# A gated delta-rule attention layer with experts: corner matmuls in the block inverse, halo and copies moved off VectorE, and decayed K folded through T once a chunk

## What was changed

The scan's step y and the add r + y are gone. Instead decayed K is transposed (turn_f, copy_ft), multiplied by T once for each chunk (w_, copy_w), and u is accumulated from two matmuls in PSUM: T times R, and that product times the state. In levels 5 and 6 of the inverse, and of the L half's key products, matmuls are cut to the nonzero corners (8 of 32x32 at level 5, 4 of 64x64 at level 6). The convolution's first three columns, nine small VectorE operations a head, become a product on GpSimd and two small VectorE operations for each of three convolutions. A copy of the weights (w_top) and one step of the softplus (f_w) go from VectorE to ScalarE, one subtraction of it is joined with another. The written orders of all engines are new.

```diff
+        def corners():
+
+            return [(slice(HALF * j, HALF * j + HALF // 2), slice(HALF * j + HALF // 2, HALF * (j + 1))) for j in range(2)]
...
+            def halo_mul(n, x):
+
+                if x == QF:
+                    pool.wait_ge(tail_q, n + 1)
+                else:
+                    pool.wait_ge(tap_done, cv(n, {KF: KL, VF: VL}[x]))
+                wait(pool, conv_done, cv(n - 1, x))
+                if n == 0:
+                    pool.wait_ge(s_nt, 2)
+                at = "qkv".index(CONVS[x][0])
+                moved = tail[:, at, 0:HALO].unsqueeze(1)
+                moved = bass.AP(moved.tensor, moved.offset, [moved.ap[0], [1, HALO], [1, HALO]])
+                nc.gpsimd.tensor_tensor(hprod[:, at], moved, bcast(convw[:, at, n, 0:HALO].unsqueeze(2), [P, HALO, HALO]), ALU.mult
...
+            def w_top(m):
+
+                act.wait_ge(w_loaded, 16 * (m + 1))
+
+                wait(act, proj_done, cv(m - 2, VF))
+                wait(act, g_proj, m - 1)
...
+            def f_w(n, s):
+                act.wait_ge(f_exp, half(n, s))
+                wait(act, d_done, half(n, s) - 1)
...
+            @of_head(0)
+            def copy_ft(h, s):
+                act.wait_ge(f_mm[s], turned_f(h))
+                nc.scalar.copy(FT[:, s], quad(LV[s])).then_inc(f_done[s], 1)
+
+            @of_head(0)
+            def copy_w(p, s):
+                act.wait_ge(f_mm[s], folded(p))
+                nc.scalar.copy(decayed(p, s)[:, 0], quad((ZB if p == H - 1 else TI)[s])).then_inc(f_done[s], 1)
 
...
                     end = back == HALO
-                    if s == F:
-                        if back > 1:
-                            dve.wait_ge(halo_step, HALO * (3 * n + (QF, KF, VF).index(x)) + back - 1)
-                        nc.vector.scalar_tensor_tensor(dst[:, 0:back], tail[:, at, HALO - back:], w, dst[:, 0:back],
+                    if s == F and back == 1:
+                        done = 3 * n + (QF, KF, VF).index(x)
+                        dve.wait_ge(halo_prod, done + 1)
+                        nc.vector.tensor_reduce(halo[:, at], hprod[:, at].rearrange("p i j -> p j i"), mybir.AxisListType.X, ALU.add
+                                                ).then_inc(halo_step, 1)
+                        dve.wait_ge(halo_step, 2 * done + 1)
+                        nc.vector.scalar_tensor_tensor(dst[:, 0:HALO], src[:, 0:HALO], convw[:, at, n, HALO:TAPS], halo[:, at],
                                                        ALU.mult, ALU.add).then_inc(halo_step, 1)
+                        dve.wait_ge(halo_step, 2 * done + 2)
                     nc.vector.scalar_tensor_tensor(dst[:, back:], src[:, 0:TH - back], w, dst[:, back:], ALU.mult, ALU.add
                                                    ).then_inc(conv_done if end else conv_step, 1)
 
...
-                dve.wait_ge(f_exp, half(n, s))
-                wait(dve, d_done, half(n, s) - 1)
-                nc.vector.tensor_scalar(fsp[:, 3], fsp[:, 1], 1.0, 1.0, ALU.add, ALU.subtract).then_inc(f_w1, 1)
                 dve.wait_ge(f_w1, half(n, s))
-                nc.vector.tensor_tensor(fsp[:, 3], fsp[:, 1], fsp[:, 3], ALU.subtract).then_inc(f_sub, 1)
...
-            def add_r(p, g):
-
-                if g:
-                    dve.wait_ge(y_mm(p), yc(p, g))
-                    r = R[:, p % 2, g // C, g % C]
-                    y_ps, _, _ = scan_ps(p)
-                    nc.vector.tensor_tensor(r, r, y_ps, ALU.add).then_inc(r_done(p), 1)
-
...
+                if s == L and l == LEVELS - 1:
+                    for b in range(C):
+                        ins = mm(quad(LV[L])[0:HALF, b, HALF:], KR[:, h % 2, L, b, 0:HALF], decayed(h, L)[:, 0, b, HALF:])
+                elif s == L and l == LEVELS - 2:
+                    for b in range(C):
+                        for own, other in corners():
+                            ins = mm(quad(LV[L])[own, b, other], KR[:, h % 2, L, b, own], decayed(h, L)[:, 0, b, other])
                 for b in range(C):
                     if s == L:
-                        ins = mm(quad(LV[L])[:, b], KR[:, h % 2, L, b], decayed(h, L)[:, 0, b])
+                        if l < LEVELS - 2:
+                            ins = mm(quad(LV[L])[:, b], KR[:, h % 2, L, b], decayed(h, L)[:, 0, b])
                     else:
...
-                    ins = mm(quad(TI[s])[:, b], NT[:, s, l - LOW, b], TM[:, s, b])
+                    if l == LOW:
+                        ins = mm(quad(TI[s])[:, b], NT[:, s, l - LOW, b], TM[:, s, b])
+                    elif l == LEVELS - 2:
+                        for own, other in corners():
+                            ins = mm(quad(TI[s])[other, b, own], NT[own, s, l - LOW, b, other], TM[own, s, b, own])
+                    else:
+                        ins = mm(quad(TI[s])[HALF:, b, 0:HALF], NT[0:HALF, s, l - LOW, b, HALF:], TM[0:HALF, s, b, 0:HALF])
...
-                        ins = mm(narrow(TI[s])[:, b], TT[:, h % 2, s, b], XL[:, s, b])
+                        if l == LOW:
+                            ins = mm(narrow(TI[s])[:, b], TT[:, h % 2, s, b], XL[:, s, b])
+                        else:
+                            for j, (own, other) in enumerate(corners()):
+                                at = slice(HALF // 2 * j, HALF // 2 * (j + 1))
+                                ins = mm(narrow(TI[s])[other, b, at], TT[other, h % 2, s, b, other], XL[other, s, b, at])
...
             @of_head(0)
-            def y_(p, g):
-
-                if g:
-                    pe.wait_ge(s_done(p), sc(p, g - 1))
-                    y_ps, _, _ = scan_ps(p)
-                    mm(y_ps, decayed(p, g // C)[:, 0, g % C], state_after(p, g - 1)).then_inc(y_mm(p), 1)
+            def turn_f(h, s):
+
+                pe.wait_ge(krt_done[s], h + 1)
+                wait(pe, f_done[s], folded(h - 1))
+                for b in range(C):
+                    ins = nc.tensor.transpose(quad(LV[s])[:, b], decayed(h, s)[:, 0, b], ident[:])
+                ins.then_inc(f_mm[s], 1)
+
+            @of_head(0)
+            def w_(p, s):
+
+                pe.wait_ge(f_done[s], turned_f(p))
+                if p == H - 1:
+                    pe.wait_ge(z_up[s], up_tt(LEVELS - 1))
+                else:
+                    pe.wait_ge(tt_copied[s], hi(p, LEVELS - 1))
+                to = quad((ZB if p == H - 1 else TI)[s])
+                for b in range(C):
+                    ins = mm(to[:, b], FT[:, s, b], TT[:, p % 2, s, b])
+                ins.then_inc(f_mm[s], 1)
 
             @of_head(0)
             def u_(p, g):
                 if g == 0:
 
                     if p == H - 1:
-                        pe.wait_ge(krt_done[L], H)
+                        for s in (L, F):
+                            pe.wait_ge(f_done[s], turned_f(p))
                     else:
                         wait(pe, g_done, p)
                 else:
-                    pe.wait_ge(r_done(p), yc(p, g))
+                    pe.wait_ge(s_done(p), sc(p, g - 1))
                 if g % C == 0:
                     pe.wait_ge(r_init, half(p, g // C))
-                    if p == H - 1:
-                        pe.wait_ge(z_up[g // C], up_tt(LEVELS - 1))
-                    else:
-                        pe.wait_ge(tt_copied[g // C], hi(p, LEVELS - 1))
-                _, u_ps, _ = scan_ps(p)
-                mm(u_ps, TT[:, p % 2, g // C, g % C], R[:, p % 2, g // C, g % C]).then_inc(u_mm(p), 1)
+                    pe.wait_ge(f_done[g // C], folded(p))
+                u_ps, _ = scan_ps(p)
+                ins = mm(u_ps, TT[:, p % 2, g // C, g % C], R[:, p % 2, g // C, g % C], start=True, stop=(g == 0))
+                if g:
+                    ins = mm(u_ps, decayed(p, g // C)[:, 0, g % C], state_after(p, g - 1), start=False, stop=True)
+                ins.then_inc(u_mm(p), 1)
...
```

More of the change, by code:

```diff
@@ L116, in build @@
         pre = sb("pre", [P, 2, TH])
-        tail = sb("tail", [P, 3, HALO])
+        tail = sb("tail", [P, 3, 2 * HALO])
+        hprod = sb("hprod", [P, 3, HALO, HALO])
+        halo = sb("halo", [P, 3, HALO])
         sq = sb("sq", [P, C, P])
@@ L676, in z_clear @@
             @of_head(0)
[L677 to L684, removed]
+            def z_clear(h, l):
+                if l == 0:
+                    pool.wait_ge(silu_done, cv(h, VF))
+                    nc.gpsimd.memset(pre[:], 0.0).then_inc(z_zero, 1)
+                elif l == 1:
+                    for s in (L, F):
+                        pool.wait_ge(low_out[s], 16 * h)
+                    nc.gpsimd.memset(NTlo, 0.0).then_inc(z_zero, 1)
+                else:
+                    pool.wait_ge(d_done, half(h, F))
+                    pool.wait_ge(sums_done, h + 1)
+                    nc.gpsimd.memset(fsp[:], 0.0).then_inc(z_zero, 1)
             @of_head(0)
@@ L703, in _ @@
                 m, n, o = h + 2, h + 1, h - 2
-                level(0, h, L)
+                halo_mul(n, QF)
+                pair_blocks(1, h, L)
```

(181 more changed lines are left out.)

570 lines of the change are left out of this document (246 added, 324 removed).

## The computation

```python
q = _short_conv(x @ q_w, q_conv_w)          # 4 taps in time, then silu; the same for k and v
gk = -exp(A_log)[:, None] * softplus(g + dt_bias)
beta = sigmoid(x @ b_w)
def step(S, inp):                           # per head, S is 128 x 128
    q_t, k_t, v_t, g_t, b_t = inp
    S = S * exp(g_t)[..., None]
    err = v_t - einsum('bhk,bhkv->bhv', k_t, S)
    S = S + b_t[..., None, None] * (k_t[..., None] * err[..., None, :])
    return S, einsum('bhk,bhkv->bhv', q_t, S)
```

## Baseline

| what | before |
|---|---|
| median of 3 runs | 1086.82 us (1080.04 to 1089.67) |
| profiled execution | 1077.97 us, span of the slowest core 1075.7 us |
| TensorE (PE) busy | 960.1 us, 89% |
| VectorE (DVE) busy | 804.7 us, 75% |
| GpSimd (POOL) busy | 737.0 us, 69% |
| ScalarE (ACT) busy | 593.7 us, 55% |
| chain that ended last | PE 58%, DVE 23%, issue 9%, DMA 5%, ACT 3%, POOL 1% |
| 512-column ScalarE activation (pre from a) | mean 688 ns |

### Profiler output for the unedited kernel

The page is one execution under the profiler, slowest core; times in us unless marked ns, Lnnn a source line. Parts: engine busy times, 40 slices in busy tenths (PEclk is TensorE's granted clock), DMA queues, the critical chain, the costliest instruction groups (busy, mean ns, idle before and its releaser), DMA issues.

```text
span 1075.7 us, 20822 instructions; the slowest of 8 cores (1053.8 to 1075.7 us)
## 1 busy us (share of the span) xinstructions
PE 960.1 (89%) x6752; PEld 856.7 (80%) x6752; DVE 804.7 (75%) x1918; ACT 593.7 (55%) x1340; POOL 737.0 (69%) x999
## 2 busy tenths in 40 slices
PE   5475797989999999999999999999999999997995
PEld 3364686979787978898989898989888989996884
DVE  5548385878778787878787878786979686444998
ACT  2846374657566666666656566666666662123330
POOL 4387576777767877787878787878787877423341
PEclk9688798999999999999999999999999999998998
DMA  3101504030312112121212121212121211031110
GB/s 115 51 17 27 60 24 64 22 70 21 41 42 54 40 24 60 36 56 35 58 34 60 32 61 35 58 32 61 30 64 29 45 26 48 2 110 58 59 30 20
DMA packets 121370, 48.75 MB, mean 45 GB/s; under 512 B 65456, under 2 KB 116656, under 8 KB 121264
## 3 DMA queue, kind: packets, MB, share of 16 engines
q1 hardware_dynamic: 121264, 47.42, 19.6%
HBM read 35.94 MB, written 11.46 MB: 44 GB/s over the span
## 4 chain that ended last, share of the span: by engine, by line
PE 58%; DVE 23%; issue 9%; DMA 5%; ACT 3%; POOL 1%; SPq 0%; DVEq 0%; POOLq 0%; ACTq 0%
PE a L1790 17%; PE ch L1790 11%; PE tiF L1790 7%; PE lvL L1790 6%; PE lvF L1790 6%; PE tiL L1790 5%; DVE pre L1169 5%; DVE pre L1167 3%; DVE NTK L1239 3%; DMA TT<-scr_TT 2%; PE a L1883 2%; DMA scr_T<-bT 1%; DVE TT L1212 1%; DVE tiF L1380 1%; DVE acc L1458 1%
## 5 line engine op out<-in xcount | busy, mean ns | idle before, releaser
L670 POOL TENSOR_TENSOR NTK<-NTK,PB 128x256 f32<-128x256 f32 x192 | 125.7, 655 | 127.3 <-issue 72.6
L1169 DVE SCALAR_TENSOR_TENSOR pre<-a,const,pre 128x511 f32<-128x511 f32 (+2 forms) x240 | 175.5, 736 | 2.1 <-ACT pre L826 1.4
L1790 PE MATMUL lvF<-FF,NTK 128*128 128x128 f32 x896 | 122.4, 280 | 6.3 <-POOL FF L673 3.5
L1790 PE MATMUL lvL<-FL,NTK 128*128 128x128 f32 x896 | 120.0, 277 | 4.4 <-POOL FL L673 2.3
L1790 PEld LDWEIGHTS lvF<-FF,NTK 128*128 128x128 f32 x896 | 114.7, 195 | 10.4 <-POOL FF L673 4.2
L1790 PEld LDWEIGHTS lvL<-FL,NTK 128*128 128x128 f32 x896 | 110.1, 194 | 5.8 <-POOL FL L673 3.0
L673 POOL TENSOR_TENSOR FF<-FF,PB 128x512 f32<-128x512 f32 x96 | 107.8, 1123 | 0.0
L1167 DVE SCALAR_TENSOR_TENSOR pre<-tail,const,pre 128x1 f32<-128x1 f32 x144 | 91.2, 633 | 14.8 <-ACT pre L826 14.0
L1790 PE MATMUL a<-xh,whh 128*128 128x512 f32 (+1 forms) x192 | 80.4, 419 | 9.7 <-DVE pre L1169 9.4
L962 ACT COPY U<-ch 128x128 f32<-128x128 f32 x120 | 31.9, 266 | 97.3 <-PE ch L1790 96.7
L1790 PE MATMUL a<-xh,whl 128*128 128x512 f32 (+1 forms) x192 | 73.7, 384 | 0.0
(11 more groups left out here) (373 smaller groups left out, 2845.9 us busy)
## 6 DMA issues: line engine op xcount, KB each, us to landing
wh<-in_heads SPq DMA_DIRECT2D x16, 512.0 KB, 7.6
scr_A<-NTK SPq DMA_DIRECT2D x30, 256.0 KB, 2.3
TM<-scr_T SPq DMA_DIRECT2D x15, 512.0 KB, 4.1
TT<-scr_TT SPq DMA_DIRECT2D x15, 512.0 KB, 5.5
fsp<-in_experts SPq DMA_DIRECT2D x6, 384.0 KB, 3.4
ow<-in_o_w SPq DMA_DIRECT2D x16, 128.0 KB, 3.8
wh<-in_experts SPq DMA_DIRECT2D x3, 384.0 KB, 3.2
R<-in_xT SPq DMA_DIRECT2D x2, 512.0 KB, 8.0
```

The costliest lines, as they stand in the source:

```text
L670: nc.gpsimd.tensor_tensor(kl, kl, bcast(pl[:, :, 1:2], [P, C * HALF // n, n]), ALU.mult)
L1169: nc.vector.scalar_tensor_tensor(dst[:, back:], src[:, 0:TH - back], w, dst[:, back:], ALU.mult, ALU.add).then_inc(conv_done if end else c ...
L1790: return nc.tensor.matmul(o, l, r, start=start, stop=stop)
```

## A guess before measuring

No engine was full alone; TensorE and VectorE led the head loop in turn. VectorE's 4 to 5 us less TensorE's 1.5 to 2 gave 40 us over 15 heads, plus 5 in the last: 1087 to 1042 us, range 1010 to 1076.

## On the chip

The kernel now needs 4.3% less time.

The kernel takes 1038.61 us at the median (1037.36 to 1041.6, 4 runs) against 1086.92 us before (1080.04 to 1089.67, 4 runs): a ratio of 0.9569, 95% interval 0.9519 to 0.9618, so 4.3% faster. The profiled execution took 1037.53 us, with a span of 1035.8 us on its slowest core.

The account below looks back on a forecast made before the run.

Parts of the forecast that it names:

- 2.7 us was forecast: Loop over heads: net saving of about 2.7 us a head, 40 us over 15 heads.
- the leading reason: Loop over heads: TensorE and VectorE lead in turn, VectorE about 23% of the chain; lightening VectorE's stretches saves time.
- how much of VectorE's work counts: Loop over heads: VectorE loses about 7.5 us of 44 a head, of which perhaps 4 to 5 us count.
- the scan's adds: Scan, in stretches led by VectorE: seven adds of 0.284 us go, 2.0 us a head.
- level 5 as neither gain nor loss: Level 5 corner matmuls on TensorE: instruction count doubles, taken as a wash.
- the case that it loses: Slower rival: TensorE limits, level 5 corners cost 76 ns each, fold's copies delay scan; 1100 us; slower by over 1%: 0.09.
- The fold costs 2.7 us: TensorE, per head: eight added transposes (0.44 us per four) and eight 128x128 matmuls (0.92 us per four), 2.7 us.
- grow by 1.5 to 2 us: TensorE, per head: net growth of 1.5 to 2 us from the fold's work less the level 6 corner savings.
- a saving of their own: Level 6 corner matmuls on TensorE: save about 0.3 us in each of three places.
- the fold as a saving by its own steps: Scan: each step loses one matmul, one add and two handovers, about 0.6 us; TensorE gains 2.7 us a head.
- 5 us in the last head: Last head's scan, taken as exposed: 5 us saved there.

## Afterwards

### Why the prediction was right in time, and which of its steps were not

The time came out at 1038.6 us where 1042 us was forecast, in the range of 1010 to 1076 us. A pass of the loop got 2.8 us shorter where 2.7 us was forecast. Direction and size were right; that the number came so close is luck, as the terms of the sum were off on both sides and cancelled.

**Main cause: VectorE's relief and the corner matmuls together.** The relief is the halo products on GpSimd and the weight copy and the softplus step on ScalarE. With these two parts alone added to the kernel before, without the fold and in the old order, the kernel took 1046.03 us against 1078.14 us, a ratio of 0.9729 (0.9665 to 0.9792): about two thirds of the 4.3%. In the new order the same two parts take the ratio from 0.9854 to 0.9569, which is 2.9%. How the two share it depends on the order. In the old one nearly all is the relief's: alone it gave 1057.13 us against 1081.49 us, a ratio of 0.9774 (0.9737 to 0.9811). In the new one undoing the relief costs 1.2% and undoing the corners 1.6%.

**Right in the old order: the leading reason.** The prediction said that the loop alternates between stretches led by TensorE and by VectorE, and that taking VectorE's small operations out of the latter is the gain. In a stretch of 12.2 us that the convolutions fill, VectorE had been busy 12.13 us and TensorE 11.71; with the relief alone TensorE was busy all 12.20 us and VectorE 10.92. In the new order this reason carries only the 1.2%.

**Wrong: how much of VectorE's work counts.** It was put at 4 to 5 us of 7.5 us a head for all of VectorE's parts, the scan's adds among them. The relief without the adds took 78.9 us off VectorE's busy time (804.7 to 725.8, 4.9 us a head) and 24.4 us off the kernel (1.5 us a head). Less than a third counted: in the stretch above TensorE was only half a microsecond behind VectorE and led once VectorE was lighter. The scan's adds, placed by the prediction in the stretches that VectorE leads, hold 0.25 us of the chain from 520 to 580 us. The chain had a better price than the busy time: the page of the kernel before gives 3% of it to the halo operations, an estimated 2 us a head.

**Wrong: the corners.** The prediction took level 5 as neither gain nor loss, on the ground that cutting it to corners doubles its instructions, and put 76 ns on each, the price with 64 weight columns, for the case that it loses. Sixteen 32x32 records take 0.37 us, 23 ns each, where eight full ones took 0.84 to 0.89 us. In the inverse alone that saves, a head, twice 0.52 us and twice 0.47 us at level 5, and twice 0.29 us at level 6 (0.60 for 0.89 us): 2.6 us, before the two groups of the L half's key products. The fold costs 2.7 us, as forecast (four groups, 0.44, 0.44, 0.89 and 0.91 us). So TensorE's work did not grow by 1.5 to 2 us; its busy time fell by 26.9 us in all, 1.7 us a head.

**Missing: that a part's worth depends on the order around it.** The corners were booked as a saving of their own. Added alone to the old kernel they are worth nothing (1083.07 against 1081.49 us, ratio 1.0029, 0.9995 to 1.0062), where VectorE leads 26% of the chain and the granted clock was lower (0.940 against 0.955 over the cores). Taken out of the new kernel they cost 1.6% (1053.66 us, ratio 0.9724 to the kernel before in place of 0.9569). VectorE's relief is not what makes them pay: with the fold in the new order and VectorE's old work kept, they still take the ratio from 0.9854 to 0.9691, and TensorE leads 73% of the chain there without them. Nor is TensorE's lead enough: with the relief alone in the old order TensorE leads 73% too, and the corners on top bring 0.9774 to 0.9729, within the intervals. Why they pay clearly in the new order alone stays open.

**Wrong: the fold as a saving by its own steps.** It was booked with seven adds off VectorE (2.0 us a head) and about 0.6 us off a scan step, against its 2.7 us of TensorE work. Added alone to the old order it made the kernel slower, 1114.21 against 1081.49 us, ratio 1.0311 (1.0267 to 1.0355): VectorE still led 28% of the chain there, and TensorE's busy time was 32.8 us longer (960.1 to 992.9). Which of its waits cost the time was not tried, and another place for its matmuls and copies might cost less. With the new order but without corners and relief it was worth 1.5% (1064.44 against 1078.14 us, ratio 0.9854, 0.9822 to 0.9887). The new order without the fold was slower than the kernel before, 1136.25 against 1083.15 us with the other parts kept, though there the restored adds stood where VectorE was busy with the small solves. So the last third of the gain belongs to the fold and the new order together; the two were not told apart, nor which moves of the order carry it.

**Wrong: 5 us in the last head.** The prediction took the last head's scan as exposed, so that shorter steps end the kernel earlier. The scan did shorten. ScalarE's copies of u, last head, before and after:

```profile
L962 ACT COPY NTK<-lvL x8: 266/267/267, 954.4 to 976.9; 128x128 f32<-128x128 f32 x8
```

```profile
L1017 ACT COPY NTK<-lvL x8: 267/267/268, 918.6 to 935.6; 128x128 f32<-128x128 f32 x8
```

Seven steps took 22.5 us and take 17.0 us, 0.8 us less each. But from the last qk copy to the first of these it is 64.0 us before (890.4 to 954.4) and 67.9 us after (850.7 to 918.6), and what is left of the gain goes after the scan; the stretch from that qk copy to the end is 185.3 and 185.1 us. The scan was not exposed: TensorE was busy 21.3 of the 22.6 us from 954.4 to 977 us. Over the whole stretch its busy time is 166.5 us before and 165.7 us after, with 63.7 and 67.6 us of it ahead of the scan: the shorter steps turned into a later start.

**Part of the loop's gain is given back to a new wait.** Once the pipeline has filled, a pass of the loop on the slowest core takes 53.9 to 55.3 us before; after, it takes 50.5 us at the least, but some take up to 54.4 us. In one long pass TensorE's chain and the queue of the DMA issues show it:

```profile
541.31 1.26 PE a L1840 x9
542.57 2.88 issue
545.46 1.13 PE tiF L1840 x8
```

```profile
533.44 0.61 SPq L475 DMA_DIRECT2D scr_T<-bT  x1
...
541.44 0.37 SPq L482 DMA_DIRECT2D TM<-scr_T  x1
```

The solved blocks are written to memory and read back, and the inverse's level 4, which waits for them, stands near the front of a pass; in TensorE's new order the level-0 group that used to run before it comes later. Here the read was issued at 541.44 us, 8.0 us after the write, and landed 3.9 us later, just as TensorE resumed at 545.46 us. A pass before that one the two issues were 5.9 us apart and the gap was 0.95 us. From 310 to 860 us such gaps add up to 7.4 us, in six passes. This was read from the trace and not tested by a run.

### What to carry to other kernels

Where two engines take turns in the lead, find for each stretch which one is full, and how far behind the second is: here the second was half a microsecond behind, and less than a third of what was taken off the first became time. Take the price of a small operation from the chain and not from its busy time: the relief took 4.9 us a head off VectorE's busy time and 1.5 us off the kernel. A part has no worth of its own: the corners gave nothing in the old order and 1.6% in the new one, and the fold lost 3% alone and gained 1.5% with the order that was written for it. So try each part both ways, added to the old kernel and taken out of the new one, and also two at a time before saying which part another one needs.

### What the runs showed of the hardware

Matmuls on small corners were far cheaper here than on the full array, and down to 64 the weights' columns set it. Four products with 64 moving columns take 0.84 us as eight records with 128 weight columns, 0.61 us with 64; cutting the rows from 128 to 64 as well leaves 0.60 us. Eight products of 32 by 32, with the moving columns cut to 32 too, take 0.37 us as sixteen records. The Trainium skill, "TensorE: Matmul & The Clock Gate", in the section on LDWEIGHTS, says that a weight load costs by its columns and not by its rows; the step from 0.61 to 0.60 us agrees. The Trainium skill, "TensorE: Matmul & The Clock Gate", in the section on the back-to-back issue gap, puts an issue floor of about 25 ns under a matmul of 1 to 64 columns. Measured, 0.37 us for sixteen records is 23 ns a record, slightly under that figure, and 46 ns a matmul, as each leaves two records.

TensorE's clock fell after a stall. With the fold undone in the new kernel, TensorE waited behind VectorE's solves, and the granted clock in the stretches from there on was (the last three numbers of a row are clock, DMA share and GB/s):

```profile
503.00:507.00 4.00, 3.37 (x33) 2.32 (x31) 3.68 (x18) 1.34 (x9) 3.92 (x5) 1.00 0.00 0
508.00:512.00 4.00, 1.26 (x8) 1.07 (x8) 3.27 (x5) 1.09 (x2) 2.36 (x3) 0.75 0.00 0
512.00:514.00 2.00, 2.00 (x8) 1.64 (x7) 0.00 (x0) 1.68 (x3) 0.00 (x0) 0.50 0.00 0
```

In the second stretch TensorE was busy 1.26 of 4 us, and the clock then stood at 0.50, the level of 1.2 GHz: a group of eight records on lvF took 1.71 us in place of 0.89.

VectorE's smallest operations had no fixed price. The old halo operation on 128x3 elements had a mean of 0.850 us before and of 0.255 us with VectorE's old work put back in the new order; on 128x2 elements it was 0.571 us and 0.724 us. The new operation on 128x3 has 0.221 us. The old ones write in turn to columns that a neighbouring operation has just written, so their recorded time may hold a wait for it; that is argued from the order of the instructions, and no run isolated it.
